# Nine steps of an output product move between the last turns, and GpSimd takes contexts ahead of weights

## The chip, the cores and the metric

The kernel runs on one Trainium2 chip, on eight of its cores. Each core works alone on half of the query rows of one batch entry; nothing is exchanged between cores. The time is the device time of the slowest core in microseconds, and lower is better. All arithmetic must hold single precision accuracy.

## What is computed

The reference is a transformer layer with cross attention, followed by one further attention layer. With batch 4, 512 tokens, width 512, 16 heads of 32, and a hidden width of 2048:

```python
q, k, v = split(layernorm(x, ln1) @ w_qkv + b_qkv)      # self attention, masked
x = x + merge(attention(q, k, v, ltor_mask)) @ w_ao + b_ao
q = layernorm(x, ln2) @ w_q + b_q                       # cross attention over the encoder's rows
k, v = split(encoder @ w_kv + b_kv)
x = x + merge(attention(q, k, v, cross_mask)) @ w_co + b_co
x = x + gelu(layernorm(x, ln3) @ w1 + b1) @ w2 + b2     # the hidden layer
q, k, v = x @ wq.T, encoder @ wk.T, encoder @ wv.T      # the last attention, one head of 512
x = x + alpha * (softmax(q @ k.T / sqrt(512)) @ v) @ wo.T
```

## The kernel before

Each core owns 256 query rows, as two tiles t = 0 and 1 of 128 rows. Every product in full precision is made of three products of split operands: a matrix is kept as a high part (rounded to the matmul's type) and a low part (the rest), and PASSES lists high times high, low times high and high times low. A product of 512 by 512 weights is therefore 12 matmuls: four chunks c of the inner width by three passes. The kernel calls each such matmul a **step**. The generator `rows_by_features(name, t, stationary)` (matmuls at L994) yields after each step, so that its steps can be placed one by one between other work; `project` (L976) is the same with features on the partitions.

The two attentions are run as 16 **slots** of four heads each (s = 0 to 15: 8 for self, 8 for cross attention, each with two row tiles of four groups of heads) and 64 **units** (one head of one row tile, u = 4 s + j). TensorE makes the scores of four units (L1092), VectorE applies the mask (`apply_mask`, L731) and then `add_away` (L742, it counts the semaphore `added`), ScalarE takes the exponential (`exponent`, L502, counts `probs`), TensorE turns the unit's tile (`turn`, four transposes at L1106), ScalarE copies it out of PSUM (`take`, L512, counts `taken`). Once all four are taken, TensorE turns the inverse row sums (`turn_scales`, L1115) and makes the context (`contexts`, L1128); ScalarE copies the scales (`take_scales`, L521), VectorE multiplies (`scale_contexts`, L757, counts `ctx_done`), and GpSimd cuts the result in a high and a low part (`cut_contexts`, L306 and L308, counts `ctx_lo`). For the last slot, 15, ScalarE (L618) and VectorE (L896) do this cut themselves.

TensorE's order is written out by hand: the generator `filling` holds all the products that lie between the slots, `fill(n)` takes the next n steps of it, and GAPS says how many go where. Its last product is `last_v` 1, of which 12 steps remain once the loop over the slots is over; they go in as fill(4), fill(3) and all_of(rest), which is 5. After `contexts(15)` come three whole products: `cross_out` 1 (the output product of the cross attention for row tile 1, whose chunk c needs the contexts of slot 12 + c, thus `ctx_lo` of at least 13 + c), and `last_v` 2 and 3, which depend on nothing recent. Then `turn_rows(3)` turns the last norm's rows (four transposes at L1005), and the hidden layer begins with `hidden(0)` (L1198).

Between `cross_out` 1 and `turn_rows(3)` lies a serial chain on other engines: `residual(CROSS, 1)` (L692), `moments(3)` (L698 to L702), `power_of(3)` on GpSimd (L300), and the two instructions of `normalise(3)` (L713, L717), all but the power on VectorE. Between `turn_rows(3)` and `hidden(0)` lie `round_rows(3)` on ScalarE (L479) and `rest_of_rows(3)` on VectorE (L723).

GpSimd's order is by hand too. `both(name, c)` rounds chunk c of a weight block (L267) and writes its low part in two pieces (L273). `add_bias(2, t)` (L295) waits until the norm of tile t has been made (`normed`) and adds a bias into the residual, which is read only at the end of the hidden layer. Engines run their instructions in order, so what stands behind a waiting instruction waits too. ORDER lists the products with their PSUM banks; the counting semaphores `made`, `ready` and `rounded` are numbered by it.

Of the kernel before, what the change touches and what calls it, by code (L numbers as in the profile page):

```python
# [62 lines left out]
         ("cross_v", 0, 6), ("self_out", 0, 7), ("cross_v", 1, 6), ("rows", 0, 6), ("cross_v", 2, 7),  # L63
         ("cross_q", 0, 6), ("turned_q", 0, 6), ("cross_v", 3, 7), ("self_out", 1, 6),
         ("last_k", 0, 7), ("rows", 1, 7), ("last_k", 1, 6), ("cross_q", 1, 7), ("turned_q", 1, 7), ("last_k", 2, 6),
         ("last_k", 3, 7), ("cross_out", 0, 6), ("last_v", 0, 7), ("last_v", 1, 6), ("rows", 2, 7), ("cross_out", 1, 0),
         ("last_v", 2, 1), ("last_v", 3, 2), ("rows", 3, 3)]
ORDER += [("hidden", m, 6 + m % 2) for m in range(M)]
ORDER += [("last_q", g, 6 + g % 2) for g in range(G)] + [("last_ctx", c, 6 + c % 2) for c in range(C)]
# [70 lines left out]
def build(nc, a, out):  # L140
    with ExitStack() as ctx:
# [118 lines left out]
        def _(pool):  # L260
# [22 lines left out]
            def both(name, c):  # L283
                round_chunk(name, c)
                rest_of_chunk(name, c)
# [73 lines left out]
            both("last_v", 3)  # L359
            power_of(2)  # L360
            cut_contexts(12)
            add_bias(2, 0)
            both("w1_0", 0)
            both("w1_0", 1)
            cut_contexts(13)
            both("w1_0", 2)
            both("w1_0", 3)
            cut_contexts(14)
            power_of(3)
            add_bias(2, 1)  # L370
            rests("w2_0")
# [65 lines left out]
        def _(act):  # L437
# [31 lines left out]
            def round_values(t):  # L469
                round_product("last_v", t, H, keys[CROSS][:, t, HI])  # L470
# [134 lines left out]
            take_scales(SLOTS - 2)  # L605
            exponent(u + 1)
            take(u)
            take(u + 1)
            exponent(u + 2)
            exponent(u + 3)  # L610
            take(u + 2)
            take(u + 3)
            round_values(1)
            take_scales(SLOTS - 1)

            act.wait_ge(ctx_done, SLOTS)
# [1 line left out]
            act.activation(queries[:, G - 1, HI, tokens(QT - 1)], scaled[:, (SLOTS - 1) % 2], ACT.Copy).then_inc(ctx_hi, 1)  # L618
            round_rows(2)
            load_table(ACT.Gelu_apprx_tanh)  # L620
            round_block("w2_0")
            round_values(2)
            round_rows(3)
# [28 lines left out]
        def _(dve):  # L652
# [230 lines left out]
            add_away(u)  # L883
            apply_mask(u + 2)
            add_away(u + 1)
            scale_contexts(SLOTS - 2)
            apply_mask(u + 3)
            add_away(u + 2)
            add_away(u + 3)
            rest_of_values(0)  # L890
            invert(SLOTS - 1)
            rest_of_values(1)
            scale_contexts(SLOTS - 1)

            dve.wait_ge(ctx_hi, SLOTS)
# [3 lines left out]
            residual(CROSS, 1)  # L899
            moments(3)  # L900
            normalise(3)
            rest_of_values(2)
            rest_of_rows(3)
            rest_of_values(3)
# [43 lines left out]
        def _(pe):  # L948
# [33 lines left out]
            def rows_by_features(name, t, stationary):  # L982

                blk = BLOCKS.index(name)
                free_bank(name, t)
                if name == "cross_q":
                    pe.wait_ge(x_cut, C + t + 1)
                for i, (c, hl, r) in enumerate(PIECES):
                    if t == 0 and i % len(PASSES) == 0:
                        block_ready(blk, c)  # L990
                    if name in ("self_out", "cross_out") and i % len(PASSES) == 0:

                        pe.wait_ge(ctx_lo, G * (QT * (name == "cross_out") + t) + c + 1)
                    mm = pe.matmul(work_bank(name, t), stationary(hl, c, t), w[:, ring_slot(blk), r, c, :],  # L994
                                   start=(i == 0), stop=(i == len(PIECES) - 1))
                    if i == len(PIECES) - 1:
                        mm.then_inc(made, 1)
                    yield
# [175 lines left out]
            fill(3)  # L1174
            turn(UNITS - 4)
            turn(UNITS - 3)
            all_of(rest)
            turn(UNITS - 2)
            turn(UNITS - 1)
            turn_rows(2)  # L1180
            turn_scales(SLOTS - 1)
            contexts(SLOTS - 1)
            pe.wait_ge(added, UNITS)
            all_of(rows_by_features("cross_out", 1, ctx_tile))
            all_of(rows_by_features("last_v", 2, enc_tile))
            all_of(rows_by_features("last_v", 3, enc_tile))
            turn_rows(3)

            def hidden(m):
                blk = BLOCKS.index(f"w1_{m // G}")  # L1190
# [128 lines left out]
```

## Time and profile before

| | us |
|---|---|
| median of 3 runs | 264.89 |
| lowest and highest of them | 264.58, 266.51 |
| the profiled execution's own time | 264.58 |
| span of its slowest core (4) | 262.8 |
| spans of all cores | 259.9 to 262.8 |

The span runs from the first to the last instruction of a core; the profiled execution took 1.8 us more than its slowest core's span. Over the span TensorE (PE) is busy for 237.6 us (90%), VectorE (DVE) for 178.1 (68%), ScalarE (ACT) for 158.0 (60%) and GpSimd (POOL) for 122.8 (47%). In the profile, L12 is line 12 of the kernel; a row of the timeline gives the start in us, the length, the engine, the line and what was written and read, how many instructions it merges, and in brackets the idle time before it with what ended it. A matmul's end is modelled and overlaps the next one's start, so the cost of a stretch on TensorE is read from start to start.

### The profile page before, as it was taken

Reading aid. Unit: us, or ns where it says so; the run is one execution under the profiler, and the core shown is the slowest. Engines: PE = TensorE matmul, PEld = TensorE weight load, DVE = VectorE, ACT = ScalarE, POOL = GpSimd, SP = SyncE. Lnnn points to the kernel's source line nnn. Section 1 sums busy time; section 2 is a strip of 40 time slices with the busy share of each in tenths; the row PEclk is TensorE's granted clock in tenths of the full one; section 3 lists DMA queues with packets and bytes.
Section 4 is the critical chain, followed back from the end, with each engine's and each line's share of the span. In section 5 each row is a group of like instructions: output and inputs, shape, how many; then the busy total and the mean of one; then the engine's idle time right before and its main releaser. Section 6 shows DMA issues by size and latency. Waiting matters only on the chain.

```text
span 262.8 us, 5393 instructions; the slowest of 8 cores (259.9 to 262.8 us)
## 1 busy us (share of the span) xinstructions
PE 237.6 (90%) x2008; PEld 192.8 (73%) x2008; DVE 178.1 (68%) x395; ACT 158.0 (60%) x346; POOL 122.8 (47%) x183
## 2 busy tenths in 40 slices
PE   0089999999999899999799999999699999999995
PEld 0077896778777677667677777668698998879795
DVE  1579808768877997668977799846584957642422
ACT  2274567678768576697676976785465445651420
POOL 1089699965158131164665731873852250170000
PEclk9999999999999999999999999999999999999999
DMA  5983796082410400104404040013076444000002
GB/s 69 317 293 82 279 309 214 19 309 75 164 40 2 162 1 2 41 2 160 116 6 162 4 150 14 0 32 131 10 252 219 163 160 160 1 2 0 0 2 80
DMA packets 6074, 27.63 MB, mean 105 GB/s; under 512 B 800, under 2 KB 1056, under 8 KB 3360
## 3 DMA queue, kind: packets, MB, share of 16 engines
q1 hardware_dynamic: 6048, 27.28, 31.8%
q8 instruction: 16, 0.26, 0.4%
q14 instruction: 10, 0.08, 0.1%
HBM read 26.76 MB, written 0.52 MB: 104 GB/s over the span
## 4 chain that ended last, share of the span: by engine, by line
PE 65%; DVE 9%; DMA 7%; ACT 6%; POOL 6%; issue 6%; SPq 0%; DVEq 0%; ACTq 0%; POOLq 0%
PE ps L994 13%; PE ps L976 10%; PE ps L1106 9%; PE ps L1198 8%; PE ps L1209 8%; POOL w L273 6%; DMA staged<-in_weights 4%; PE ps L1092 4%; PE ps L1128 4%; DMA xr<-in_x 3%; ACT tile L502 2%; PE ps L1253 2%; PE ps L1264 2%; PE ps L1235 2%; PE ps L1115 1%
## 5 line engine op out<-in xcount | busy, mean ns | idle before, releaser
L273 POOL TENSOR_TENSOR w<-staged,w 128x256 fp32r<-128x256 f32 x108 | 84.2, 811 | 47.7 <-ACT w L452 33.4
L512 ACT ACTIVATE pT<-ps 128x512 f32<-128x512 f32 x64 | 36.2, 592 | 26.3 <-PE ps L1106 26.0
L502 ACT ACTIVATE tile<-tile,least 128x512 f32<-128x512 f32 x64 | 45.9, 718 | 6.0 <-DVE least L742 5.5
L731 DVE SCALAR_TENSOR_TENSOR ps<-ps,mask 128x512 f32<-128x512 f32 x64 | 42.8, 691 | 3.5 <-PE ps L1092 3.5
L742 DVE CUSTOM_DVE_ANT_0 tile<-ps,away 128x512 f32<-128x512 f32 x64 | 42.4, 681 | 0.5 <-ACT away L493 0.5
L1106 PE MATMUL ps<-ident,tile 128*128 128x128 f32 x256 | 36.3, 275 | 4.2 <-DVE scaled L757 3.2
L1106 PEld LDWEIGHTS ps<-ident,tile 128*128 128x128 f32 x256 | 29.5, 140 | 13.3 <-ACT tile L502 6.3
L452 ACT ACTIVATE w<-staged 128x512 fp32r<-128x512 f32 x52 | 28.6, 620 | 6.1 <-DMA staged<-in_weights 3.5
L976 PE MATMUL ps<-enc,w 128*128 128x512 f32 x96 | 28.9, 418 | 0.0
L994 PE MATMUL ps<-w,enc 128*128 128x512 f32 x96 | 28.8, 414 | 0.0
L1198 PEld LDWEIGHTS ps<-xT,w 128*128 128x128 f32 x192 | 24.9, 191 | 3.7 <-issue 1.8
L1198 PE MATMUL ps<-xT,w 128*128 128x256 f32 x192 | 25.5, 283 | 2.2 <-DVE xT L723 1.6
L1209 PE MATMUL ps<-w,hT 128*128 128x512 f32 x96 | 24.4, 393 | 0.0
L826 DVE TENSOR_TENSOR w<-staged,w 128x512 fp32r<-128x512 f32 x26 | 20.9, 849 | 5.0 <-ACT w L452 4.9
L306 POOL CAST queries<-scaled 128x128 fp32r<-128x128 f32 x15 | 4.4, 290 | 41.3 <-DVE scaled L757 41.3
L994 PEld LDWEIGHTS ps<-w,enc 128*128 128x128 f32 x96 | 17.0, 189 | 4.5 <-issue 2.0
L976 PEld LDWEIGHTS ps<-enc,w 128*128 128x128 f32 x96 | 16.6, 189 | 4.5 <-issue 1.8
L994 PE MATMUL ps<-w,xT 128*128 128x512 f32 x72 | 19.5, 406 | 0.0
L1209 PEld LDWEIGHTS ps<-w,hT 128*128 128x128 f32 x96 | 17.1, 189 | 2.9
L630 ACT ACTIVATE gel<-ps,cols 128x256 f32<-128x256 f32 x16 | 7.5, 470 | 18.5 <-PE ps L1198 18.5
L1128 PE MATMUL ps<-pT,values 128*32 128x128 f32 x512 | 16.9, 273 | 0.0
L1092 PE MATMUL ps<-keys,queries 32*128 32x512 f32 x192 | 15.6, 424 | 0.8 <-issue 0.5
(99 smaller groups left out, 347.4 us busy)
## 6 DMA issues: line engine op xcount, KB each, us to landing
staged<-in_weights SPq DMA_DIRECT2D x20, 1024.0 KB, 5.3
staged<-in_enc SPq DMA_DIRECT2D x1, 1024.0 KB, 6.6
bias_out<-in_rows SPq DMA_DIRECT2D x3, 256.0 KB, 4.6
xr<-in_x SPq DMA_DIRECT2D x2, 256.0 KB, 5.6
xh<-in_x SPq DMA_DIRECT2D x2, 256.0 KB, 8.0
bias_v<-in_rows SPq DMA_DIRECT2D x2, 256.0 KB, 10.3
mask<-in_mask_self SPq DMA_DIRECT2D x1, 512.0 KB, 7.5
norm_s<-in_rows SPq DMA_DIRECT2D x2, 256.0 KB, 6.2
```

The lines of the kernel that those rows point to most:

```text
L273: last = pool.tensor_tensor(block_part(n, LO)[:, c, first:first + PIECE], staged[:, n % STAGES, c, first:first + PIECE], block_part(n, HI) ...
L452: act.activation(block_part(n, HI)[:, c], staged[:, n % STAGES, c], ACT.Copy).then_inc(w_hi[n], 1)
L502: act.activation(tile[:, u % TILES], tile[:, u % TILES], ACT.Exp, scale=-1.0, bias=least[:, u % TILES:u % TILES + 1], accum_out=rowsum[:, ...
L512: act.activation(pT[:, u % P_HEADS], turn_bank(u).rearrange("p (k q) -> p k q", k=KT), ACT.Copy)\
L731: dve.scalar_tensor_tensor(score_bank(u), score_bank(u), -float(HD) ** -0.5, mask[:, t], ALU.mult, ALU.mult).then_inc(masked, 1)
L742: dve.tensor_tensor_reduce(out=tile[:, u % TILES], in0=score_bank(u), in1=away[:, t], scale=1.0, scalar=3.0e38, op0=ALU.add, op1=ALU.min, ...
L976: mm = pe.matmul(work_bank(name, g)[:, 0:n], w[:, ring_slot(blk), hl, c, g * P:(g + 1) * P], moving[:, r, c, :], start=(i == 0), stop=(i = ...
L994: mm = pe.matmul(work_bank(name, t), stationary(hl, c, t), w[:, ring_slot(blk), r, c, :], start=(i == 0), stop=(i == len(PIECES) - 1))
L1106: mm = pe.transpose(turn_bank(u)[:, k * P:(k + 1) * P], tile[:, u % TILES, k * P:(k + 1) * P], ident[:])
L1128: mm = pe.matmul(ctx_bank[j * HD:(j + 1) * HD, :], values[which][:, k, h * HD:(h + 1) * HD], pT[:, (GH * s + j) % P_HEADS, k, :], start=(k ...
L1198: mm = pe.matmul(work_bank("hidden", m)[:, 0:R], w[:, ring_slot(blk), hl, c, m % G * P:(m % G + 1) * P], xT2[:, r, c, :], start=(i == 0), ...
L1209: mm = pe.matmul(mlp_bank(t), hT[:, m % HIDDEN, hl, t * P:(t + 1) * P], w[:, ring_slot(blk), r, k, :], start=(m == 0 and (hl, r) == PASSES ...
```

## The change

Three things are moved; no instruction is added to or taken from any engine but for waits.

1. On TensorE, nine of the twelve steps of `cross_out` 1 go between the last turns: four ahead of `turn(62)`, two ahead of `turn(63)`, three behind `turn_rows(2)`. The five steps of `last_v` 1 that stood there go behind `contexts(15)`: four of them, then two steps of `last_v` 2, then the three remaining steps of `cross_out` 1, the last step of `last_v` 1 and the other ten of `last_v` 2. The wait for the score banks, `added`, is given per product. `cross_out` 1 is finished before `last_v` 1, so ORDER and with it the numbering of `made` and `ready` change.
2. `turn_rows(3)` goes after the fifth step of `last_v` 3, with seven steps behind it.
3. On GpSimd, `add_bias(2, 0)` goes behind the first two chunks of `w1_0` and `cut_contexts(13)`, and `cut_contexts(14)` goes ahead of the other two chunks.

With that, ScalarE takes unit 61 after the exponential of unit 62, and rounds `last_v` 1 after the table load; VectorE masks unit 63 ahead of scaling slot 14's contexts, and writes the low part of `last_v` 1 after `normalise(3)`.

```diff
--- before.py
+++ after.py
@@ -63,7 +63,7 @@
          ("cross_v", 0, 6), ("self_out", 0, 7), ("cross_v", 1, 6), ("rows", 0, 6), ("cross_v", 2, 7),
          ("cross_q", 0, 6), ("turned_q", 0, 6), ("cross_v", 3, 7), ("self_out", 1, 6),
          ("last_k", 0, 7), ("rows", 1, 7), ("last_k", 1, 6), ("cross_q", 1, 7), ("turned_q", 1, 7), ("last_k", 2, 6),
-         ("last_k", 3, 7), ("cross_out", 0, 6), ("last_v", 0, 7), ("last_v", 1, 6), ("rows", 2, 7), ("cross_out", 1, 0),
+         ("last_k", 3, 7), ("cross_out", 0, 6), ("last_v", 0, 7), ("rows", 2, 7), ("cross_out", 1, 0), ("last_v", 1, 6),
          ("last_v", 2, 1), ("last_v", 3, 2), ("rows", 3, 3)]
 ORDER += [("hidden", m, 6 + m % 2) for m in range(M)]
 ORDER += [("last_q", g, 6 + g % 2) for g in range(G)] + [("last_ctx", c, 6 + c % 2) for c in range(C)]
@@ -359,13 +359,13 @@
             both("last_v", 3)
             power_of(2)
             cut_contexts(12)
-            add_bias(2, 0)
             both("w1_0", 0)
             both("w1_0", 1)
             cut_contexts(13)
+            add_bias(2, 0)
+            cut_contexts(14)
             both("w1_0", 2)
             both("w1_0", 3)
-            cut_contexts(14)
             power_of(3)
             add_bias(2, 1)
             rests("w2_0")
@@ -605,12 +605,11 @@
             take_scales(SLOTS - 2)
             exponent(u + 1)
             take(u)
+            exponent(u + 2)
             take(u + 1)
-            exponent(u + 2)
             exponent(u + 3)
             take(u + 2)
             take(u + 3)
-            round_values(1)
             take_scales(SLOTS - 1)
 
             act.wait_ge(ctx_done, SLOTS)
@@ -618,6 +617,7 @@
             act.activation(queries[:, G - 1, HI, tokens(QT - 1)], scaled[:, (SLOTS - 1) % 2], ACT.Copy).then_inc(ctx_hi, 1)
             round_rows(2)
             load_table(ACT.Gelu_apprx_tanh)
+            round_values(1)
             round_block("w2_0")
             round_values(2)
             round_rows(3)
@@ -883,13 +883,12 @@
             add_away(u)
             apply_mask(u + 2)
             add_away(u + 1)
+            apply_mask(u + 3)
             scale_contexts(SLOTS - 2)
-            apply_mask(u + 3)
             add_away(u + 2)
             add_away(u + 3)
             rest_of_values(0)
             invert(SLOTS - 1)
-            rest_of_values(1)
             scale_contexts(SLOTS - 1)
 
             dve.wait_ge(ctx_hi, SLOTS)
@@ -899,6 +898,7 @@
             residual(CROSS, 1)
             moments(3)
             normalise(3)
+            rest_of_values(1)
             rest_of_values(2)
             rest_of_rows(3)
             rest_of_values(3)
@@ -983,6 +983,10 @@
 
                 blk = BLOCKS.index(name)
                 free_bank(name, t)
+                if (name, t) == ("cross_out", 1):
+                    pe.wait_ge(added, UNITS - 3)
+                elif (name, t) == ("last_v", 2):
+                    pe.wait_ge(added, UNITS)
                 if name == "cross_q":
                     pe.wait_ge(x_cut, C + t + 1)
                 for i, (c, hl, r) in enumerate(PIECES):
@@ -1174,17 +1178,25 @@
             fill(3)
             turn(UNITS - 4)
             turn(UNITS - 3)
-            all_of(rest)
+            output = rows_by_features("cross_out", 1, ctx_tile)
+            all_of(islice(output, 4))
             turn(UNITS - 2)
+            all_of(islice(output, 2))
             turn(UNITS - 1)
             turn_rows(2)
+            all_of(islice(output, 3))
             turn_scales(SLOTS - 1)
             contexts(SLOTS - 1)
-            pe.wait_ge(added, UNITS)
-            all_of(rows_by_features("cross_out", 1, ctx_tile))
-            all_of(rows_by_features("last_v", 2, enc_tile))
-            all_of(rows_by_features("last_v", 3, enc_tile))
+            fill(4)
+            third = rows_by_features("last_v", 2, enc_tile)
+            all_of(islice(third, 2))
+            all_of(output)
+            all_of(rest)
+            all_of(third)
+            fourth = rows_by_features("last_v", 3, enc_tile)
+            all_of(islice(fourth, 5))
             turn_rows(3)
+            all_of(fourth)
 
             def hidden(m):
                 blk = BLOCKS.index(f"w1_{m // G}")
```

## Rows read from the trace of the kernel before

**Rows 1.** Span and granted TensorE clock of the slowest core.
```profile
core 4: 262.8 us, clock 1.000
```
**Rows 2.** Timeline of TensorE (PE), core 4, from the last slot on.
```profile
168.95 0.96 PE L994 MATMUL ps<-w,enc 128*128 128x512 f32 x3
169.83 1.06 PE L1106 MATMUL ps<-ident,tile 128*128 128x128 f32 x8
170.65 1.41 PE L994 MATMUL ps<-w,enc 128*128 128x512 f32 x5
172.34 1.35 PE L1106 MATMUL ps<-ident,tile 128*128 128x128 f32 x8 [0.27 <-ACT tile L502]
173.53 0.60 PE L1005 MATMUL ps<-ident,xh 128*128 128x128 f32 x4
174.06 0.43 PE L1115 MATMUL ps<-ident,inv 128*32 128x128 f32 x8
174.38 1.08 PE L1128 MATMUL ps<-pT,values 128*32 128x128 f32 x32
175.39 3.02 PE L994 MATMUL ps<-w,queries 128*128 128x512 f32 x12
178.25 5.61 PE L994 MATMUL ps<-w,enc 128*128 128x512 f32 x24
183.69 0.60 PE L1005 MATMUL ps<-ident,xh 128*128 128x128 f32 x4
185.90 3.10 PE L1198 MATMUL ps<-xT,w 128*128 128x256 f32 x24 [1.61 <-DVE xT L723]
189.58 1.70 PE L1198 MATMUL ps<-xT,w 128*128 128x256 f32 x12 [0.57 <-DVE hT L912]
...
195.33 1.59 PE L1198 MATMUL ps<-xT,w 128*128 128x256 f32 x12
```
**Rows 3.** Timeline of VectorE (DVE), core 4, same stretch.
```profile
163.37 0.75 DVE L713 SCALAR_TENSOR_TENSOR xh<-xr,mv,norm_s 128x512 f32<-128x512 f32 x1
...
165.36 0.29 DVE L757 TENSOR_TENSOR scaled<-ps,scaled 128x128 f32<-128x128 f32 x1 [0.46 <-ACT scaled L521]
...
166.83 0.68 DVE L742 CUSTOM_DVE_ANT_0 tile<-ps,away 128x512 f32<-128x512 f32 x1
...
176.50 0.29 DVE L896 TENSOR_TENSOR queries<-scaled,queries 128x128 fp32r<-128x128 f32 x1 [0.38 <-ACT queries L618]
...
181.55 0.75 DVE L717 SCALAR_TENSOR_TENSOR xh<-xh,rstd,norm_b 128x512 f32<-128x512 f32 x1 [0.52 <-POOL rstd L300]
...
184.96 0.69 DVE L723 TENSOR_TENSOR xT<-ps,xT 128x512 fp32r<-128x512 f32 x1 [2.06 <-ACT xT L479]
```
**Rows 4.** Timeline of GpSimd (POOL), core 4, same stretch.
```profile
159.30 0.46 POOL L308 TENSOR_TENSOR queries<-scaled,queries 128x128 fp32r<-128x128 f32 x1
164.98 1.27 POOL L295 TENSOR_TENSOR xr<-xr,bias_out 128x512 f32<-128x512 f32 x1 [5.22 <-DVE xh L717]
...
171.09 0.61 POOL L267 CAST w<-staged 128x512 fp32r<-128x512 f32 x1
...
175.19 0.29 POOL L306 CAST queries<-scaled 128x128 fp32r<-128x128 f32 x1
...
190.11 3.78 POOL L273 TENSOR_TENSOR w<-staged,w 128x256 fp32r<-128x256 f32 x4 [0.87 <-ACT w L452]
```
**Rows 5.** Timeline of ScalarE (ACT), core 4, around units 60 to 63.
```profile
170.50 1.09 ACT L512 ACTIVATE pT<-ps 128x512 f32<-128x512 f32 x2 [0.43 <-PE ps L1106]
171.47 0.72 ACT L502 ACTIVATE tile<-tile,least 128x512 f32<-128x512 f32 x1
...
172.17 0.72 ACT L502 ACTIVATE tile<-tile,least 128x512 f32<-128x512 f32 x1
```
**Rows 6.** Single lines, whole span: count, shortest/median/longest duration in ns.
```profile
L300 POOL TENSOR_TENSOR rstd<-std,power x4: 548/554/1014, 88.0 to 180.4; 128x1 f32<-128x1 f32 x4
...
L912 DVE TENSOR_TENSOR hT<-gel,hT x16: 424/426/836, 188.7 to 228.9; 128x256 fp32r<-128x256 f32 x16
```

## The prediction

> **What bounds the kernel now.** I read the spans of the cores first: core 4 is the slowest, at a full clock all through [rows 1], so no step below rests on a change of clock. TensorE is the busiest engine by far, so the question is where it stands still. I went down TensorE's timeline from the last slot into the hidden layer [rows 2]. The reader is to see three gaps: 0.27 us ahead of the last two turns (it waits for the exponential of unit 62), 1.61 us ahead of the hidden layer's first product (it waits for the low part of the turned rows), and 0.57 us ahead of the third hidden product. The second is the large one. Then VectorE, GpSimd and ScalarE in the same stretch [rows 3 to 5] say what each gap waits for.
>
> The chain into the 1.61 us gap is: the turning of the norm's rows begins at 183.69, ScalarE rounds them, VectorE writes the rest at 184.96 [rows 3], and the hidden product starts at 185.90 [rows 2]. From the start of the turns to the product that is 185.90 - 183.69 = 2.21 us, in which TensorE works for 0.6. Ahead of that, the norm was ready long before: its last instruction starts at 181.55 and takes 0.75, so it ends at 182.30 [rows 3], 1.4 us before TensorE has finished the 24 steps of `last_v` 2 and 3 and turns to it. So this gap is one of order, not of work. Taking the norm's chain as a length: `cross_out` 1 ends at 178.25 on TensorE's timeline, and the norm at 182.30: 4.05 us.
>
> **The price of a step.** 24 steps in a row take 183.69 - 178.25 = 5.44 us, 0.227 each; 12 of `cross_out` take 178.25 - 175.39 = 2.86, 0.238 each. Three steps alone between other work take 169.83 - 168.95 = 0.88 [rows 2], 0.2 more than 3 x 0.227. I take 0.227 a step and 0.2 once for every separate stretch of steps; the change makes three stretches out of one ahead of `contexts(15)`, and cuts another in two at `turn_rows(3)`. The bounds for a stretch are nothing and 0.2.
>
> **TensorE up to contexts(15).** Up to the turns of units 60 and 61 at 169.83 nothing ahead on TensorE is moved; steps start at 170.65 as before. Four steps cost 0.91 + 0.2, up to 171.76. The turn of unit 62 needs its exponential. ScalarE takes units 60 and 61 in 0.97 us from 170.50, then the exponentials start at 171.47 and 172.17 [rows 5]; with the take of 61 behind the first exponential, that one starts about 0.49 sooner, so its result comes at 172.34 - 0.49 = 171.85. The second exponential stays where it is (the same work stands ahead of it) and ends, with its accumulator, near 173.0. So `turn(62)` at 171.85, until about 172.3; two steps, 0.65, to 172.95; `turn(63)` at 173.0, and `turn_rows(2)` at 173.53, as before. The six steps are thus free: they lie in time in which TensorE held five steps and 0.27 us of idling before. Then `turn_rows(2)`, 174.06 - 173.53 = 0.53; three steps, 0.88, which are not covered by anything; `turn_scales`, 174.38 - 174.06 = 0.32 [rows 2]. `contexts(15)` starts at 175.26 instead of 174.38 and ends at 176.27 instead of 175.39: **0.88 later**.
>
> **The end of cross_out 1.** Its last three steps need the cut of slot 15. That chain (ScalarE, VectorE, ScalarE, VectorE) ends at 176.50 + 0.29 = 176.79 [rows 3], 1.40 after the contexts' end at 175.39 [rows 2]. Now it ends at 177.67. Six steps stand in between, 6 x 0.227 plus a small start, 176.27 to 177.7: they just cover it. Three more steps, 0.68: the product ends at 178.38 instead of 178.25, **0.13 later**. So bringing nine steps forward does not by itself bring the product forward. It fills a wait at the price of moving the contexts; the gain comes from what lies behind: the 24 steps that stood ahead of `turn_rows(3)` become 16, and seven stand behind it, under the rows' chain.
>
> **turn_rows(3) and the hidden layer.** The norm ends 0.13 later, 182.43. TensorE has 1 + 10 + 5 = 16 steps for that time, 3.63, and reaches `turn_rows(3)` at about 182.05: it waits 0.4 us. From 182.43 the rows' chain of 2.21 ends at 184.64. TensorE meanwhile turns (0.53) and takes seven steps (1.59 + 0.2) up to 184.75. The later of the two is 184.75, against 185.90: **1.15 us sooner**; with no cost for stretches 184.64, or 1.26. Two remainders of `last_v` on VectorE fall between the norm and the rows' remainder and have some 1 us of room there; ScalarE's rounding of the value rows comes before.
>
> **GpSimd.** Before, it idles 5.22 us ahead of the bias [rows 4]. Now it goes on at 159.30 + 0.46 = 159.76 with two chunks. A chunk costs (175.19 - 171.09) / 2 = 2.05, so it is free again at about 163.8. `cut_contexts(13)` needs the scaled contexts, whose instruction starts at 165.36 [rows 3]: it is done near 166.5, the bias near 167.8, `cut_contexts(14)` near 170.5 instead of after 175.19 [rows 4]. Two chunks more end near 174.6. The cuts of 13 and 14 have to be there for the nine steps, and they are, by 1 us and by 4. Without this part of the change the six steps with chunks 1 and 2 would have waited until 171.1 and 176.0; so it enables the rest and gains nothing itself: priced at nothing. In what it displaces the bias has no reader before the end of the hidden layer. Its new overlap is the first half of the norm of tile 0 at 163.37 [rows 3], which reads two SBUF tensors. Where the two engines meet like this, the trace has both ends: the power of `power_of` takes 1014 ns beside a norm instruction and 554 otherwise, and VectorE's hidden remainder 836 beside GpSimd's weights and 424 alone [rows 6]. The overlap here is 163.8 - 163.37 = 0.46, and VectorE waited 0.46 for ScalarE right behind it [rows 3], so I take nothing, with 0.46 as the upper bound.
> The Trainium skill speaks against this part: "SBUF — State Buffer", section "Who interferes with whom", says that a VectorE instruction with two SBUF inputs and a GpSimd instruction reading SBUF cannot run together, and the later one waits out the other. The doubled durations agree with it; by that rule too the norm starts at 163.8, and the sum stays as it is.
>
> **What follows in the hidden layer.** From its third product on, TensorE has no gap in the hidden layer; the 0.57 us gap [rows 2] is a chain that starts with the hidden product and moves with it. So the shift is kept unless weights are late. The next are `w1_1`: GpSimd's part ends at 190.11 + 3.78 = 193.89 [rows 4], and its reader starts at 195.33 [rows 2]. The reader comes at 194.2, and GpSimd, who waited 0.87 there for ScalarE [rows 4], ends near 193.1. Room of about 1 us remains; later blocks follow TensorE's own pace. DMA issues move with the chunks' ends, the one behind `w1_0` 0.6 sooner.
>
> **Sum.** 185.90 - 184.75 = 1.15, rounded to 1.2 towards the other bound, off the profiled execution's 264.58 (span 262.8 plus 1.8), gives 263.4. That run stands 0.31 below the median shown; the forecast is made to the median, 264.89 - 1.2 = 263.7.
>
> **The rivals.**
> - *The cover breaks* (0.20): contexts 0.88 later make slot 15's cut late, and the norm's chain is the bound from there on, so every delay counts in full. For it: my margins are 0.03 at the cut and below zero at `turn_rows(3)`. Against it: each link is timed in the trace. With 0.3 to 0.8 us more the gain is 0.4 to 0.9; taken at 0.6: 264.3.
> - *Nothing is gained* (0.08): as above by over 0.8 us, or the weights of `w1_1` come last. They would have to slip 1 us; 264.9.
> - *Larger gain* (0.12): stretches cost nothing, `contexts(15)` moves 0.4 less and the product ends before 178.1. At most all of 1.61 and 0.27: 263.0.
> - *Slower* (0.06): GpSimd's four chunks' work from 159.76 to 163.8 blocks VectorE, which is dense there with masks. If each of VectorE's instructions were held up as the hidden remainder is, half of these 4.05 us, 2.0, less the 0.46 of room, would be lost: 264.89 + 1.55 - 1.2 = 265.2. If it were blocked outright, 4.05 - 0.46 = 3.6 is lost: 267.3. It decides from 1.66 us of blocking on. Against it: the masks read PSUM and one SBUF tensor only, and `add_away` at 166.83, which runs beside GpSimd's chunks behind the bias, takes 0.68 [rows 3].
> - *The forecast* (0.54): gain of 0.9 to 1.5.
>
> **How the numbers follow.** The forecast's own range is 263.4 to 264.0, with some 0.3 for the spread of a median of three. Taking in the broken cover and the larger gain gives 262.7 to 265.0. Faster by over 1% would need 2.65 us, more than all gaps in this stretch together (2.45): 0.04. Slower by over 1% takes the outright block: 0.04. Within 1%, which is about what a measurement of this kernel can tell from no change: 0.92.
>
> **What would show it.** Right: no gap over 0.2 us ahead of the first hidden product; a new gap of about 0.4 ahead of `turn_rows(3)`; `contexts(15)` starting some 0.9 later than before; the rows' turning at 182.4; GpSimd's `cut_contexts(14)` near 170. Wrong: if `cross_out` 1's last three steps wait for the cut, or the mask instructions are longer between 159.8 and 163.8, or a gap comes up in the hidden layer ahead of `w1_1`'s reader.

## The result and the profile after

| | before | after |
|---|---|---|
| median, us (7 runs each) | 264.83 | 263.18 |
| lowest and highest | 263.95, 266.51 | 262.39, 264.78 |
| ratio, 95% interval | | 0.9948, 0.9924 to 0.9972 |

The change makes the kernel faster by some 0.5%: 1.65 us by the medians, 0.7 to 2.0 by the interval. In a later series beside the experiments the same kernel came to 0.993 (0.991 to 0.995). All of that is less than 1%, so a ratio alone can't tell which part of the change does it; the experiments below are read from the timelines.

The cores differ from each other by 2 to 3 us in either kernel, and in both most of that difference is there before the changed stretch begins. So the timelines are read here against a mark that is common to all: the start of the turns of units 60 and 61 on TensorE, which nothing ahead of it moves. I call times from there **relative**. Before, the mark is at 169.83 [rows 2]. After, on core 6, the slowest, it is at 169.32. TensorE's timeline of the changed kernel (start, length, line, what it writes and reads; steps are at L998 now, turns at L1110, hidden products at L1210):

```profile
169.32 1.06 PE L1110 MATMUL ps<-ident,tile 128*128 128x128 f32 x8
170.14 1.17 PE L998 MATMUL ps<-w,queries 128*128 128x512 f32 x4
171.34 0.66 PE L1110 MATMUL ps<-ident,tile 128*128 128x128 f32 x4
171.75 0.72 PE L998 MATMUL ps<-w,queries 128*128 128x512 f32 x2
172.53 0.66 PE L1110 MATMUL ps<-ident,tile 128*128 128x128 f32 x4
173.02 0.60 PE L1009 MATMUL ps<-ident,xh 128*128 128x128 f32 x4
173.38 0.95 PE L998 MATMUL ps<-w,queries 128*128 128x512 f32 x3
174.25 0.42 PE L1119 MATMUL ps<-ident,inv 128*32 128x128 f32 x8
174.49 1.06 PE L1132 MATMUL ps<-pT,values 128*32 128x128 f32 x32
175.48 1.66 PE L998 MATMUL ps<-w,enc 128*128 128x512 f32 x6
176.98 0.93 PE L998 MATMUL ps<-w,queries 128*128 128x512 f32 x3
177.75 3.79 PE L998 MATMUL ps<-w,enc 128*128 128x512 f32 x16
181.86 0.66 PE L1009 MATMUL ps<-ident,xh 128*128 128x128 f32 x4 [0.33 <-DVE xh L717]
182.28 1.88 PE L998 MATMUL ps<-w,enc 128*128 128x512 f32 x7
184.14 3.11 PE L1210 MATMUL ps<-xT,w 128*128 128x256 f32 x24
187.74 1.69 PE L1210 MATMUL ps<-xT,w 128*128 128x256 f32 x12 [0.49 <-DVE hT L912]
```

The gap of 1.61 us ahead of the hidden layer [rows 2] is gone, and one of 0.33 has come up ahead of the turning of the norm's rows. The hidden layer starts at 184.14 - 169.32 = 14.82 relative, against 185.90 - 169.83 = 16.07. That is 1.25 us. The product `cross_out` 1 ends at 177.75 - 169.32 = 8.43, against 178.25 - 169.83 = 8.42 before: nine of its twelve steps were brought forward, and its end did not move. From the mark to the end of the span the eight cores take 93.0 us before (median; 92.9 to 93.5) and 91.6 after (91.6 to 92.0).

GpSimd and VectorE of the changed kernel show the other two parts. GpSimd makes two weight chunks in the time in which it waited before [rows 4]; its last instruction on them is still running when the norm's first instruction starts on VectorE, and that one takes 1.07 us instead of 0.75:

```profile
161.96 1.43 POOL L273 TENSOR_TENSOR w<-staged,w 128x256 fp32r<-128x256 f32 x2
165.21 0.29 POOL L306 CAST queries<-scaled 128x128 fp32r<-128x128 f32 x1 [1.82 <-DVE scaled L757]
...
169.24 0.29 POOL L306 CAST queries<-scaled 128x128 fp32r<-128x128 f32 x1 [1.94 <-DVE scaled L757]
```

```profile
162.86 1.07 DVE L713 SCALAR_TENSOR_TENSOR xh<-xr,mv,norm_s 128x512 f32<-128x512 f32 x1
...
176.60 0.29 DVE L895 TENSOR_TENSOR queries<-scaled,queries 128x128 fp32r<-128x128 f32 x1 [0.38 <-ACT queries L617]
...
181.06 0.75 DVE L717 SCALAR_TENSOR_TENSOR xh<-xh,rstd,norm_b 128x512 f32<-128x512 f32 x1 [0.52 <-POOL rstd L300]
181.73 1.28 DVE L657 TENSOR_TENSOR keys<-ps,keys 128x512 fp32r<-128x512 f32 x2
183.19 0.69 DVE L723 TENSOR_TENSOR xT<-ps,xT 128x512 fp32r<-128x512 f32 x1 [0.18 <-ACT xT L479]
```

The cut of slot 15 ends at 176.60 + 0.29 = 176.89, just ahead of the three steps at 176.98 that need it. They do wait for it. The weights of a step are loaded (PEld) ahead of it, those for the step at 177.75 from 177.52 on. The load for these three steps came only when the cut was there:

```profile
176.94 0.54 PEld L998 LDWEIGHTS ps<-w,queries 128*128 128x128 f32 x3 [0.24 <-DVE queries L895]
```

The six steps before take 176.98 - 175.48 = 1.50 us, against 1.36 for six steps of a long row, so the wait costs TensorE some 0.1 us (an estimate from these two numbers).

### The profile page after: what moved, and what is told of

It is laid out like the page before. It is cut to its first block, busy times and chain, and to the rows that moved or that the text cites. A ratio compares the mean times of both kernels' runs of the same rounds, so it can differ in the third digit from the quotient of the medians.

```text
span 261.0 us, 5394 instructions; the slowest of 8 cores (258.7 to 261.0 us)
## 1 busy us (share of the span) xinstructions
PE 238.0 (91%) x2008; PEld 192.6 (74%) x2008; DVE 179.7 (69%) x395; ACT 157.9 (60%) x346; POOL 123.6 (47%) x183
## 4 chain that ended last, share of the span: by engine, by line
PE 72%; DVE 13%; ACT 5%; issue 5%; DMA 3%; POOL 0%; SPq 0%; DVEq 0%; ACTq 0%
PE ps L998 15%; PE ps L976 12%; PE ps L1110 9%; PE ps L1210 8%; PE ps L1221 8%; PE ps L1096 4%; PE ps L1132 4%; DMA xr<-in_x 3%; ACT tile L502 2%; PE ps L1265 2%; PE ps L1276 2%; PE ps L1247 2%; DVE xT L852 2%; PE ps L1119 1%; DVE w L826 1%
## 5 line engine op out<-in xcount | busy, mean ns | idle before, releaser
L1110 PE MATMUL ps<-ident,tile 128*128 128x128 f32 x256 | 36.4, 275 | 3.5 <-DVE scaled L757 3.2
L1110 PEld LDWEIGHTS ps<-ident,tile 128*128 128x128 f32 x256 | 29.5, 140 | 12.7 <-ACT tile L502 5.7
L998 PE MATMUL ps<-w,enc 128*128 128x512 f32 x96 | 29.1, 416 | 0.0
L1210 PEld LDWEIGHTS ps<-xT,w 128*128 128x128 f32 x192 | 24.8, 191 | 2.2 <-DVE hT L912 0.7
L1210 PE MATMUL ps<-xT,w 128*128 128x256 f32 x192 | 25.5, 283 | 0.5 <-DVE hT L912 0.5
L998 PEld LDWEIGHTS ps<-w,enc 128*128 128x128 f32 x96 | 16.9, 189 | 4.6 <-issue 2.2
L998 PE MATMUL ps<-w,xT 128*128 128x512 f32 x72 | 19.5, 406 | 0.0
```

The costliest lines, as they stand in the source:

```text
L1110: mm = pe.transpose(turn_bank(u)[:, k * P:(k + 1) * P], tile[:, u % TILES, k * P:(k + 1) * P], ident[:])
L1210: mm = pe.matmul(work_bank("hidden", m)[:, 0:R], w[:, ring_slot(blk), hl, c, m % G * P:(m % G + 1) * P], xT2[:, r, c, :], start=(i == 0), ...
```

## Experiments: what carries the gain

**The turning of the rows alone (e1).** The kernel before, with the second part of the change only.

```diff
-            all_of(rows_by_features("last_v", 3, enc_tile))
-            turn_rows(3)
+            fourth = rows_by_features("last_v", 3, enc_tile)
+            all_of(islice(fourth, 5))
+            turn_rows(3)
+            all_of(fourth)
```

> The kernel before with part 2 alone: turn_rows(3) stands behind five steps of last_v 3 with seven behind it; the nine steps stay behind contexts(15) and GpSimd keeps its order. I measure the stretch on TensorE from the turns of units 60 and 61 to the first hidden product: 185.90 - 169.83 = 16.07 us before, 184.14 - 169.32 = 14.82 after the whole change. My theory (the gain is the rows' and the norm's chain being covered, the nine steps bring nothing): cross_out 1 ends 8.42 after those turns as before, the norm lets turn_rows(3) start at 12.5, and the hidden layer starts at 14.8, so 1.2 us faster than before and level with the whole change within 0.1. Rival (the nine steps carry the gain because they bring the product forward): 15.4 to 16.0, half of the gain or less.

Ratio to the kernel before 0.9967 (0.9937 to 0.9997). TensorE's timeline from the contexts of slot 15 on (core 5, whose mark is at 171.05; its granted clock was 0.91 between 120 and 140 us, as in core 1 of the changed kernel above, which lies ahead of the stretch read here and is likely why its mark is late):

```profile
175.59 1.08 PE L1128 MATMUL ps<-pT,values 128*32 128x128 f32 x32
...
179.45 4.01 PE L994 MATMUL ps<-w,enc 128*128 128x512 f32 x17
183.57 0.66 PE L1005 MATMUL ps<-ident,xh 128*128 128x128 f32 x4
...
185.84 3.11 PE L1200 MATMUL ps<-xT,w 128*128 128x256 f32 x24
```

The hidden layer starts at 185.84 - 171.05 = 14.79 relative; from the mark to the end the cores take 91.5 us (median), against 91.6 with the whole change. By the timeline these few lines do all that the whole change does; the interval of the ratio, which is wide, overlaps that of the whole change. The contexts start 4.54 after the mark, as before, and the product ends at 8.40: what the nine steps win by being early, the later contexts take away.

**All but the turning of the rows (e2).** The changed kernel, with `turn_rows(3)` behind `last_v` 3.

```diff
-            all_of(islice(fourth, 5))
-            turn_rows(3)
             all_of(fourth)
+            turn_rows(3)
```

> The changed kernel without part 2: turn_rows(3) stands behind all twelve steps of last_v 3. My theory: cross_out 1 ends 8.43 after the turns of units 60 and 61, 23 steps at 0.227 follow, turn_rows(3) starts near 13.75, and ScalarE's and VectorE's 2.2 us are uncovered again, so the hidden layer starts at 15.9 to 16.0 against 14.82 with the whole change and 16.07 before: a gap of 1.6 us ahead of it, and hardly faster than before (0.1 us). Rival (the nine steps carry the gain): 14.8 to 15.4.

Ratio 0.9975 (0.9947 to 1.0003). Core 6, mark at 169.96:

```profile
178.39 5.38 PE L998 MATMUL ps<-w,enc 128*128 128x512 f32 x23
...
185.82 3.11 PE L1209 MATMUL ps<-xT,w 128*128 128x256 f32 x24 [1.61 <-DVE xT L723]
189.72 1.70 PE L1209 MATMUL ps<-xT,w 128*128 128x256 f32 x12 [0.79 <-DVE hT L912]
```

The gap of 1.61 is back. The hidden layer starts at 15.86, 0.2 sooner than before, as 23 steps stand behind the product instead of 24. That 0.2 is lost at once: the gap ahead of the third hidden product grows from 0.57 to 0.79. From the mark to the end it is 92.9 against 93.0. The nine steps and the two other engines' orders are worth 0.1 us on their own. Rival and theory are told apart: the gain is the rows' chain, now covered by seven steps.

**GpSimd's part alone (e4).** The kernel before, with GpSimd's new order.

```diff
             cut_contexts(12)
-            add_bias(2, 0)
             both("w1_0", 0)
             both("w1_0", 1)
             cut_contexts(13)
+            add_bias(2, 0)
+            cut_contexts(14)
             both("w1_0", 2)
             both("w1_0", 3)
-            cut_contexts(14)
```

> The kernel before with GpSimd's new order alone. My theory: nothing is gained and nothing lost, 16.07 us from the turns of units 60 and 61 to the hidden layer; the first half of the norm of tile 0 takes 1.07 us instead of 0.75 because GpSimd still works on w1_0 beside it, and VectorE has 0.46 us of room behind it. Rival (GpSimd's load in that stretch slows VectorE's masks, or the longer norm instruction reaches TensorE): the stretch from contexts(13) to the turns of units 60 and 61, 169.83 - 163.53 = 6.30 before, grows by 0.1 to 0.4; or the cuts being early shortens the 16.07.

In its one execution the hidden layer starts at 185.37 - 169.31 = 16.06 and the whole from the mark on takes 93.0: nothing gained, nothing lost. The norm's instruction is the long one; the stretch ahead of the mark is 6.32 against 6.30, and the two masks beside GpSimd's chunks take 0.69 and 0.67 as before.

```profile
162.83 1.08 DVE L713 SCALAR_TENSOR_TENSOR xh<-xr,mv,norm_s 128x512 f32<-128x512 f32 x1
```

**The changed kernel without GpSimd's part (e3).** That diff undone in the changed kernel:

```diff
             cut_contexts(12)
+            add_bias(2, 0)
             both("w1_0", 0)
             both("w1_0", 1)
             cut_contexts(13)
-            add_bias(2, 0)
-            cut_contexts(14)
             both("w1_0", 2)
             both("w1_0", 3)
+            cut_contexts(14)
```

> The changed kernel with GpSimd's order of before: cut_contexts(14) behind all chunks of w1_0. My theory (the GpSimd part gains nothing itself but the three steps behind turn_rows(2) need it): they wait for the cut that ends near 6.2 after the turns of units 60 and 61, against 4.06 where they start now, so 2.1 to 2.2 us are lost in one gap ahead of them, contexts(15) and all behind it move by as much, and the hidden layer starts at 17.0: about 0.9 us slower than the kernel before. Rival (the steps could be served without it, or the wait is absorbed by the 0.33 ahead of turn_rows(3)): at or below 14.9 to 16.0. The norm's first half instruction should be back at 0.75 us from 1.07.

Ratio 1.0102 (1.0038 to 1.0167), thus slower than before, and by more than expected. Core 0 (mark at 168.91):

```profile
175.20 1.64 PE L998 MATMUL ps<-w,queries 128*128 128x512 f32 x3 [1.99 <-POOL queries L308]
176.77 0.66 PE L1119 MATMUL ps<-ident,inv 128*32 128x128 f32 x8
177.20 1.77 PE L1132 MATMUL ps<-pT,values 128*32 128x128 f32 x32
178.90 1.66 PE L998 MATMUL ps<-w,enc 128*128 128x512 f32 x6
```

The wait is where it was expected, up to 175.20 - 168.91 = 6.29. But then three steps take 1.57 us from start to start instead of 0.87, the scales 0.43 instead of 0.24, and the contexts 1.70 instead of 0.99; the hidden layer starts at 187.55 - 168.91 = 18.64 instead of 17.0. The table by stretches, core 0 (busy time of each engine, with TensorE's granted clock as the number in front of the DMA share), shows why:

```profile
174.00:177.00 3.00, 1.80 (x9) 1.03 (x13) 0.00 (x0) 0.00 (x0) 1.07 (x3) 0.71 0.46 123
177.00:180.00 3.00, 3.00 (x45) 2.50 (x38) 0.29 (x1) 0.60 (x3) 0.00 (x0) 0.72 0.56 232
180.00:183.00 3.00, 3.00 (x15) 2.31 (x14) 2.48 (x5) 2.97 (x6) 0.00 (x0) 1.00 0.00 0
```

The granted clock is 0.71 and 0.72 in the two stretches behind the gap: it spent part of each at the lower of its two levels, 1.2 instead of 2.4 GHz. The gap is 1.93 to 1.99 us in all eight cores. Core 4, with 1.96, keeps its clock at 1.00; its hidden layer starts at 185.60 - 168.54 = 17.06, which is the time expected. So the GpSimd part, priced at nothing, is what makes the rest harmless: without it the wait costs 2.2 us, and the clock, in seven cores of eight, up to 1.6 more.

**The same with the gap filled (e8).**

```diff
             turn_rows(2)
+            pe.wait_ge(added, UNITS)
+            for _ in range(16):
+                pe.transpose(ps[:, 1, 0:P], ident[:], ident[:])
             all_of(islice(output, 3))
```

> The kernel with GpSimd's old order (e3) and, ahead of the three steps that wait 1.99 us for the cut, sixteen transposes of the identity into a PSUM bank that is free there; they compute nothing that is used. In e3 seven of eight cores show a lower granted clock right behind that gap (their mean clocks are 0.987 to 0.994) and take 18.5 to 18.7 us from the turns of units 60 and 61 to the hidden layer, the eighth keeps its clock and takes 17.06. If the fall follows TensorE's standing still: all cores at 17.0 to 17.2 with the clock at full, and 1.3 to 1.6 us faster than e3, so 0.9 us slower than the kernel before. If the fall has another cause (the DMA traffic of the weights in that stretch, other cores), the transposes leave it in most cores, at 18.5.

In the profiled execution all eight cores keep a clock of 1.000 and start the hidden layer at 17.02 to 17.04 relative; the ratio to the kernel before is 1.0042 (1.0014 to 1.007), a loss of 1.1 us, and 0.8 by the trace from the mark to the end (93.85 against 93.0). The gap itself shrank to 0.21 and ends at the same relative 6.26. Core 0 (mark at 166.30), the gap and the stretch behind it:

```profile
172.56 0.96 PE L998 MATMUL ps<-w,queries 128*128 128x512 f32 x3 [0.21 <-POOL queries L308]
```

```profile
171.40:174.40 3.00, 2.79 (x48) 2.14 (x50) 0.00 (x0) 0.00 (x0) 1.02 (x3) 1.00 0.45 137
```

The other engines' work is that of e3, and so is the DMA traffic at the gap (137 GB/s here, 123 in the same stretch of e3's core 0). So the fall of the clock does follow TensorE's standing still. The gap of 1.61 of the kernel before did not bring it on: all eight cores there, and in e2, have a granted clock of 1.00 from 172 to 192 us. That the length alone decides is not shown: 24 steps in a row stand ahead of that gap and turns ahead of this one, and core 4 kept its clock with 1.96 where cores 3 and 7 lost theirs with 1.93.

## Experiments: what the chain is made of

**A remainder between the moments and the norm (e7).**

```diff
             moments(3)
-            normalise(3)
             rest_of_values(1)
+            normalise(3)
```

> The changed kernel with VectorE's low part of last_v 1 between the moments and the norm of tile 1 instead of behind the norm. It adds an instruction of 0.6 us to the chain that turn_rows(3) waits for. My theory: GpSimd's power takes 1.02 us there because the norm's first half, which reads two tensors of SBUF, holds it up; beside an instruction that reads one it takes 0.55 and is over before the norm's first half ends. So the second half starts only 0.1 later (11.84 instead of 11.74 after the turns of units 60 and 61), and the gap ahead of turn_rows(3) grows from 0.33 to 0.43. Rival (the power is slow by itself, after long idling): it keeps 1.02, the norm's second half still starts 0.1 later but with a wait for the power of up to 0.5 gone; or the chain is 0.6 longer and the gap 0.93.

VectorE and GpSimd in its one execution (core 5, mark at 170.46):

```profile
180.91 0.68 DVE L657 TENSOR_TENSOR keys<-ps,keys 128x512 fp32r<-128x512 f32 x1
181.50 0.74 DVE L713 SCALAR_TENSOR_TENSOR xh<-xr,mv,norm_s 128x512 f32<-128x512 f32 x1
182.28 0.75 DVE L717 SCALAR_TENSOR_TENSOR xh<-xh,rstd,norm_b 128x512 f32<-128x512 f32 x1
```

```profile
181.07 0.55 POOL L300 TENSOR_TENSOR rstd<-std,power 128x1 f32<-128x1 f32 x1 [5.74 <-DVE std L702]
```

The power takes 0.55 after an idle time of 5.74 us, as long as in the changed kernel, where it takes 1.02. So it isn't slow from idling: it was held up by the norm's first instruction. The norm's second half starts at 182.28 - 170.46 = 11.82 against 11.74; the gap ahead of `turn_rows(3)` is 0.39 and the hidden layer starts at 14.90, 0.08 later. An instruction of 0.6 us went in for 0.08. The Trainium skill, "SBUF — State Buffer", section "Who interferes with whom", states this rule (a VectorE instruction with two SBUF inputs and a GpSimd instruction reading SBUF exclude each other for a whole instruction, in the order of issue); the 1.02 and 0.55 here, and the 1.08 and 0.75 of the norm in e4 and e3, agree with it in both directions. Only the size is smaller than for a whole instruction: in the changed kernel GpSimd's ends at 161.96 + 1.43 = 163.39, 0.53 us after the norm's starts at 162.86, and the norm's takes 0.32 longer.

**Six steps ahead instead of nine (e5).**

```diff
             turn_rows(2)
-            all_of(islice(output, 3))
             turn_scales(SLOTS - 1)
             contexts(SLOTS - 1)
-            fill(4)
-            third = rows_by_features("last_v", 2, enc_tile)
-            all_of(islice(third, 2))
+            all_of(islice(output, 3))
+            fill(3)
             all_of(output)
             all_of(rest)
+            third = rows_by_features("last_v", 2, enc_tile)
             all_of(third)
```

> The changed kernel with six steps of cross_out 1 ahead instead of nine: the three behind turn_rows(2) go behind contexts(15), followed by three steps of last_v 1, the last three of cross_out 1, the other two of last_v 1 and all of last_v 2; last_v 3 with turn_rows(3) after its fifth step as now. My theory (the three steps behind turn_rows(2) are the only uncovered ones and push contexts(15) 0.6 us later, the cut's chain of 1.41 after it is covered by six steps of any kind): contexts(15) starts 4.55 after the turns of units 60 and 61 instead of 5.17, cross_out 1 ends at 7.8 instead of 8.43, turn_rows(3) doesn't wait, and the hidden layer starts at 14.4 to 14.5 instead of 14.82: 0.35 us faster than the changed kernel. Rival (the end is set by TensorE's work alone, or the norm's chain has other bounds): 14.7 to 14.9.

Ratio 0.9907 (0.9879 to 0.9936). Core 7, mark at 169.61:

```profile
174.17 1.08 PE L1132 MATMUL ps<-pT,values 128*32 128x128 f32 x32
...
176.67 0.93 PE L998 MATMUL ps<-w,queries 128*128 128x512 f32 x3
177.44 4.50 PE L998 MATMUL ps<-w,enc 128*128 128x512 f32 x19
181.77 0.60 PE L1009 MATMUL ps<-ident,xh 128*128 128x128 f32 x4
...
183.99 3.10 PE L1209 MATMUL ps<-xT,w 128*128 128x256 f32 x24
```

The contexts start at 4.56 relative, as before the change, the product ends at 7.83, 0.60 sooner than in either kernel, and there is no gap ahead of the rows' turning. The hidden layer starts at 14.38. From the mark to the end: 91.0 us against 91.6, and 91.5 in e1, where no step is ahead. The six steps do pay once the three uncovered ones are left out. The product's end is now set by the cut of slot 15: from the start of the contexts to its end it is 3.27 us here and 3.26 in the changed kernel, and the weights of its last three steps wait for the cut here too.

Some 0.15 of the 0.6 us between e5 and the changed kernel come from a gap that none of the edits was meant to touch, the one ahead of the third hidden product: 0.57 us before, 0.49 changed, 0.79 in e2, 0.34 here. It waits for VectorE, whose first rounding of the hidden rows starts 2.21 to 2.22 us after the hidden layer in each of the four and takes 0.54, 0.46, 0.77 and 0.30. In the kernel before and in the changed one:

```profile
188.11 0.54 DVE L910 CAST hT<-gel 128x256 fp32r<-128x256 f32 x1 [1.87 <-ACT gel L630]
```

```profile
186.36 0.46 DVE L910 CAST hT<-gel 128x256 fp32r<-128x256 f32 x1 [0.84 <-ACT gel L630]
```

GpSimd's row of weights runs beside it in all four, so where the rounding falls in that row is the likely reason; no run shows it by itself.

**The third hidden product in another bank (e6).** As e5, with one line of ORDER:

```diff
-ORDER += [("hidden", m, 6 + m % 2) for m in range(M)]
+ORDER += [("hidden", m, 4 if m == 2 else 6 + m % 2) for m in range(M)]
```

> As the one with six steps ahead, and the third hidden product goes to PSUM bank 4, which is free by then, instead of bank 6, which waits until VectorE has finished the first hidden tile. My theory: the gap of 0.49 us ahead of the third hidden product goes, since it waits for its bank only; the first to third hidden products run on without a gap, and the weights of w1_1 are ready just in time (GpSimd ends them near 192.95 in the changed kernel, the reader would come at 193.0 minus the 0.35, and GpSimd is earlier by 0.6 with the norm). In all 0.85 us faster than the changed kernel, 2.2 faster than before. Rival: the wait is only moved to the fifth hidden product, which finds w1_1 unfinished, or to the second layer's first product: then no more than the 0.35 of the other kernel.

Ratio 0.9924 (0.9895 to 0.9954). The gap ahead of the third hidden product is gone, all three are one stretch, but 0.24 us of waiting came back ahead of the fifth product, for `w1_1` from GpSimd, whose eleven merged pieces end at 183.80 + 9.14 = 192.94. In the lines (core 4, mark at 169.90) it is the 193.09 - 191.46 = 1.63 us for six matmuls that take 1.39 in the kernel before:

```profile
184.26 4.54 PE L1209 MATMUL ps<-xT,w 128*128 128x256 f32 x36
...
191.46 1.55 PE L1220 MATMUL ps<-w,hT 128*128 128x512 f32 x6
193.09 1.66 PE L1209 MATMUL ps<-xT,w 128*128 128x256 f32 x12
```

So theory and rival both hold in part: 90.7 us from the mark on, 0.3 under e5 and not the 0.5. The medians of e5 and e6 don't tell them apart.

**The bias last (e9), and waiting for the norm (e10).** GpSimd adds the bias of tile 1 after `w2_0` and `w1_1`:

```diff
             power_of(3)
-            add_bias(2, 1)
             rests("w2_0")
-            for name in ("w1_1", "w1_2", "w1_3", "last_out"):
+            rests("w1_1")
+            add_bias(2, 1)
+            for name in ("w1_2", "w1_3", "last_out"):
```

> As the kernel with six steps ahead and the third hidden product in bank 4 (e6), and GpSimd adds the bias of tile 1 after the low parts of w2_0 and w1_1 instead of before them. In e6 the 0.34 us gap ahead of the third hidden product went, but 0.24 came back ahead of the fifth, when GpSimd finished w1_1 at 192.94. My theory: GpSimd's 1.26 us of bias ahead of these weights are what makes w1_1 late; with the bias behind, w1_1 ends 1.2 sooner, the gap is gone and the second layer's second product starts 0.24 sooner against the turns of units 60 and 61 than in e6 (24.45 instead of 24.69): 262.0 to 262.4. Rival (VectorE's two chunks of w1_1, which run at 1.1 us each beside GpSimd, or ScalarE's rounding end as late): 24.6 to 24.7 again.

Ratio 0.9904 (0.9878 to 0.993), and 90.6 from the mark on, hardly less than e6. The gap ahead of the fifth product is gone, but the third product of the second layer starts at 24.62 relative, and not at the 24.45 I expected, because the hidden layer now starts at 14.60 instead of 14.38. VectorE (core 0, mark at 168.88) and GpSimd:

```profile
180.00 1.14 DVE L718 SCALAR_TENSOR_TENSOR xh<-xh,rstd,norm_b 128x512 f32<-128x512 f32 x1 [0.52 <-POOL rstd L300]
```

```profile
179.86 6.05 POOL L273 TENSOR_TENSOR w<-staged,w 128x256 fp32r<-128x256 f32 x8
```

By moving the bias, which had to wait for the norm, I had also taken away what kept GpSimd's weights off the norm. With a wait in its place:

```diff
             power_of(3)
+            pool.wait_ge(normed, KT + len(NORMS))
             rests("w2_0")
```

> As e9, and GpSimd waits for the norm of tile 1 before it starts on w2_0. In e9 it started at once, and the norm's second instruction took 1.14 us instead of 0.75, so that turn_rows(3) started 12.32 after the turns of units 60 and 61 instead of 12.14 and the hidden layer 14.60 instead of 14.37. My theory (the two engines can't read two SBUF tensors and one at the same time): with the wait that instruction is back at 0.75, the hidden layer starts at 14.37, and with no gap ahead of the fifth hidden product its second layer's third product starts at 24.4 to 24.45 against 24.62 in e9 and 24.69 in e6; 0.2 us faster than e9 by the trace. Rival: w1_1 comes late again since GpSimd starts later, 24.6 to 24.7.

> The changed kernel once more, beside e10 on the same chip, so that the two can be set against the same runs of the kernel before. By the trace it runs 91.6 us from the turns of units 60 and 61 to its end, against 93.0 before, 91.0 with six steps ahead and about 90.4 to 90.5 expected for e10: ratios of 0.995 for the changed kernel and 0.990 for e10.

In e10 (core 2, mark at 169.59) the norm's instruction is back at 0.75, the hidden layer starts at 14.36 and the second layer's third product at 24.39; from the mark to the end it takes 90.4 us.

```profile
180.72 0.75 DVE L719 SCALAR_TENSOR_TENSOR xh<-xh,rstd,norm_b 128x512 f32<-128x512 f32 x1 [0.52 <-POOL rstd L300]
```

Against the same runs of the kernel before: 0.9881 (0.9844 to 0.9918) for e10, 0.993 (0.991 to 0.995) for the changed kernel, whose trace gives 91.6 again. It beats both kernels.

## Why the prediction was right, and where it was off

The forecast was 263.7 in a range of 262.7 to 265.0; measured, 263.18. The large step, the 1.61 us gap covered by seven steps, is as described. Several small ones around it were mis-sized and partly cancel. The gain was sized at 1.2 against 1.4 on the trace and 1.65 by the medians.

- **The gap of 1.61 is one of order.** Right: by the timeline e1 has the whole gain from it alone.
- **The six steps are free.** Right: the turns of units 62 and 63 start at 2.02 and 3.21 relative, and `turn_rows(2)` at 3.70, the time that it had before.
- **contexts(15) 0.88 later.** Mis-sized: it starts at 5.17 instead of 4.55, 0.62 later. I added the costs of rows' turns (0.53), steps and scales (0.32) as they were in the old neighbourhood. In the new one the rows' turns take 0.36 and the scales 0.24; the old 0.32 held a wait for ScalarE's copy of unit 63:

```profile
174.38 0.81 PEld L1128 LDWEIGHTS ps<-pT,values 128*32 128x32 f32 x32 [0.16 <-ACT pT L512]
```

- **cross_out 1 ends 0.13 later.** It ends 0.01 later (8.43 and 8.42). The contexts' 0.26 is the same slip; half of it is used up again, as the six steps took 1.50 instead of 1.43 and the last three 0.77 instead of 0.68. "They just cover it" was wrong: with six steps the weights of the last three stood waiting for the cut, which was one of my signs of being wrong. It costs only some 0.1 us. That the three steps ahead of the contexts are the uncovered ones is what e5 shows: without them the product ends 0.60 sooner.
- **turn_rows(3) waits 0.4, hidden layer 1.15 to 1.26 sooner.** 0.33 and 1.25. The 0.2 for a separate stretch held: three steps alone took 0.87 again. The sum put the hidden layer at 184.75 - 169.83 = 14.92 relative and it came at 14.82: the turning of the norm's rows starts 0.06 sooner than I had it and takes 0.42 instead of 0.53, and the seven steps take 1.86 instead of 1.79. So these slips nearly cancel, and that the sum is this close is partly luck.
- **Room for VectorE's two remainders.** I said some 1 us. They end at 183.01, and the rows' remainder starts at 183.19: 0.18 was left. It held, but with far less to spare than I said.
- **GpSimd at nothing.** Right in the sum (e4). The overlap with the norm was 0.53 long, more than the 0.46 I had as the bound, but it cost VectorE only 0.32, which fits into its wait. But I placed its need wrongly: the first six steps would have waited for neither cut. It is the three behind `turn_rows(2)` that wait, up to 6.29 relative (e3). And my price for losing this cover had no clock in it.
- **Nothing is lost in the hidden layer.** Right, but not because the 0.57 us gap moves along unchanged: it varies with VectorE's rounding (e5), and came out at 0.49, which adds 0.08. At the start of the last output product (254.26 - 169.83 = 84.43 before, 252.39 - 169.32 = 83.07 after) the lead is 1.36; what is left to the 1.40 of the medians is less than the cores differ by.
- The rest between 1.4 on the trace and 1.65 by the medians is within the measurement: the interval's lower end is a gain of 0.7.

The rival of a broken cover came up in a small way, by the some 0.1 us of waiting for the cut; the contexts' coming 0.26 earlier than forecast more than made up for it, so it did not reach its price of 0.3 to 0.8. The rival of blocked masks is excluded by e4.

## What to carry to other kernels

Look for the serial chains around a turn or a norm, and ask for each what runs on the busy engine meanwhile: splitting one independent product around the turn gave all of the 1.4 us, while bringing nine steps of the product forward gave 0.1, because three of them pushed the work that its own last steps wait for. With six, some 0.5 us came on top (e5 against e1). Move only as many steps ahead as there is idle time to hold them. And before a step goes ahead of an engine's old order, look at what stands in front of its input there.

## What the runs showed of the hardware that was not expected

- A gap of 1.93 to 1.99 us on TensorE was followed in seven of eight cores by stretches at a lower granted clock (0.71 and 0.72 on core 0), and that cost up to 1.6 us on top of the gap; with the gap filled by transposes to 0.21 the clock stayed at 1.000 in all eight (e3, e8). The gap of 1.61 in the kernel before had no such effect.
- An instruction of VectorE with two SBUF inputs and one of GpSimd hold each other up in both directions: the power on GpSimd 1.02 instead of 0.55 us, the norm on VectorE 1.08 and 1.14 instead of 0.75 (e4, e7, e9). Which one pays depends on which was first, so moving an instruction on the idle engine can lengthen one on the path: 0.2 us in e9.
- The same four transposes (`turn_rows(2)`) cost 0.53 us from start to start ahead of `turn_scales` and 0.36 ahead of steps. At this scale a cost belongs to a pair of neighbours, and not to an instruction.
